# Two weight chunks reduced before the first softmax, value rows placed from other queues, other warm-up counts and other banks for the late queries

## The edit

The maxima and constants of weight chunks 0 and 1 move ahead of the softmax of tile 0 on VectorE, and each later chunk moves one tile earlier. GpSimd issues no value placement: ScalarE issues the first 4 and SyncE the other 8. GpSimd takes chunk 1 directly after chunk 0, and the remainder of the projection weights behind it; ScalarE copies their upper part earlier. The warm-up steps go from 48, 44, 20 to 76, 24, 16. The late queries use banks 0 and 2 instead of 0 and 1, with the waits of the scores to suit. The reciprocal of the softmax sums stands between the two halves of a chunk's maxima, and the preparations of the first feed-forward rows move to later tiles.

```diff
-        xam = sb("xam", [P, XB], F32)
+        xam = sb("xam", [P, 2, XB], F32)
...
-        W_BANK, W_START_BANK = 3, 7
+        W_BANK, W_START_BANK = 3, T1_BANKS[TILES - 1]
...
-        WQ_AT = {0: 2, 1: 3, 2: 4, 3: 5, 4: 6, 5: 7}
+        WQ_AT = {0: (2, 3), 1: (4,), 2: (5,), 3: (6,), 4: (7,)}
         NORM_AT = {3: 0, 4: 1, 5: 2, 6: 3}
-        PREP_AT = {4: 0, 5: 1, 6: 2, 7: 3}
+        PREP_AT = {5: (0,), 6: (1, 2), 7: (3,)}
+        Q_BANKS = (0, 2)
         T3_AT = {5: 0, 6: 1}
-        WARM_UP = (48, 44, 20)
-        LAST_EARLY, AM_FIRST = 3, 2
+        ACT_PLACES = 4
+        WARM_UP = (76, 24, 16)
+        XAM_FIRST, AM_FIRST = 2, 2
...
@@ SyncE, place_values
-                for c, r, k, n, h, slot in runs[0::2]:
+                for c, r, k, n, h, slot in runs[ACT_PLACES:]:
                     sp.dma_start(vals[r:r + n, c, slot], v_rows[k:k + n, h]).then_inc(vals_placed, 16)
...
@@ GpSimd
-            def place_values():
-                pool.wait_ge(v_rows_ready, 1)
-                for c, r, k, n, h, slot in runs[1::2]:
-                    nc.gpsimd.dma_start(vals[r:r + n, c, slot], v_rows[k:k + n, h]).then_inc(vals_placed_pool, 16)
...
             split_b()
-            place_values()
             quantize_weights(0)
+            quantize_weights(1)
             pool.wait_ge(wp_hi_ready, 1)
             nc.gpsimd.tensor_tensor(wp_lo[:], wp_raw, wp_hi[:].bitcast(F32), ALU.subtract).then_inc(wp_lo_ready, 1)
-            quantize_weights(1)
...
@@ ScalarE
             nc.scalar.copy(v_rows[0:KEYS, :, :, 0:HD], bank[V_BANK][0:KEYS, :].rearrange("k (f h d) -> k h f d", f=2, h=HH)
                            ).then_inc(v_rows_ready, 1)
+            act.wait_ge(v_rows_ready, 1)
+            act.wait_ge(zeroed, 7)
+            for c, r, k, n, h, slot in runs[:ACT_PLACES]:
+                nc.scalar.dma_start(vals[r:r + n, c, slot], v_rows[k:k + n, h]).then_inc(vals_placed_act, 16)
             exponentials(0, 0, 1)
...
                 evacuate_probs(t, 3)
                 if last:
                     gelu(0, 3)
+                if t == 0:
+                    act.wait_ge(wp_loaded, 16)
+                    nc.scalar.copy(wp_hi[:], wp_raw).then_inc(wp_hi_ready, 1)
                 if more:
                     exponentials(t + 1, 0, 2)
                 if t == 0:
-                    act.wait_ge(wp_loaded, 16)
-                    nc.scalar.copy(wp_hi[:], wp_raw).then_inc(wp_hi_ready, 1)
                     exponentials(t + 1, 2, 1)
                 for g in Q_AT.get(t, ()):
-                    evacuate_q(1, g, g % 2)
+                    evacuate_q(1, g, Q_BANKS[g % 2])
...
@@ VectorE
+            def invert_sums(t):
+                dve.wait_ge(av_done, 2 * t + 2)
+                at_least(dve, o_ready, t)
+                nc.vector.reciprocal(sums, av[:, :, :, HD]).then_inc(rz_ready, 1)
+
             def normalize_o(t):
-                dve.wait_ge(av_done, 2 * t + 2)
-                sums = rz[:].rearrange("p (b h) -> p b h", b=2)
-                nc.vector.reciprocal(sums, av[:, :, :, HD]).then_inc(rz_ready, 1)
                 dve.wait_ge(rz_ready, t + 1)
...
                 dve.wait_ge(wchunk_loaded[c % 2][hf], 16 * (c // 2 + 1))
-                if c == 1:
-                    dve.wait_ge(xn_lo_ready, TILES)
+                at_least(dve, wchunk_mag, c)
...
+            def prepare_x(t):
+                maxima_x(t)
+                exponents_x(t)
+                constants_x(t)
...
             lower_q(0, 1, 1)
+            weight_maxima(0, 0)
+            weight_maxima(0, 1)
+            scale_weights(0)
             bias_added(0, 0)
             maxima(0, 0)
-            for hf in range(2):
-                weight_maxima(0, hf)
+            weight_maxima(1, 0)
             lower_q(0, 2, 2)
-            scale_weights(0)
+            weight_maxima(1, 1)
+            scale_weights(1)
             lower_q(0, 3, 3)
...
             lower_xn(QT + 3)
-            weight_maxima(1, 0)
-            weight_maxima(1, 1)
-            scale_weights(1)
             for t in range(TILES):
...
-                if t in PREP_AT:
-                    s = PREP_AT[t]
-                    maxima_x(s)
-                    exponents_x(s)
-                    constants_x(s)
+                first, *others = PREP_AT.get(t, (None,))
+                if first is not None:
+                    prepare_x(first)
...
-                if t in WQ_AT:
-                    weight_maxima(WQ_AT[t], 0)
+                chunk, *more_chunks = WQ_AT.get(t, (None,))
+                if chunk is not None:
+                    weight_maxima(chunk, 0)
+                invert_sums(t)
+                if chunk is not None:
+                    weight_maxima(chunk, 1)
                 normalize_o(t)
-                if t in WQ_AT:
-                    weight_maxima(WQ_AT[t], 1)
-                    scale_weights(WQ_AT[t])
+                if chunk is not None:
+                    scale_weights(chunk)
+                for c in more_chunks:
+                    weight_maxima(c, 0)
                 for g in Q_AT.get(t, ()):
-                    lower_q(1, g, g % 2)
+                    lower_q(1, g, Q_BANKS[g % 2])
+                for c in more_chunks:
+                    weight_maxima(c, 1)
+                    scale_weights(c)
...
                 lower_o(t)
+                for i in others:
+                    prepare_x(i)
...
@@ TensorE
-                pe.wait_ge(q_lo_ready, 2 * hf + 2 if t == 0 else G if t == 1 else G + 2 if t == 2 else 2 * G)
+                pe.wait_ge(q_lo_ready, 2 * hf + 2 if t == 0 else G if t == 1 else G + 1 + hf if t == 2 else G + 3 + hf if t == 3 else 2 * G)
...
             transpose_xn(QT + 2)
+            pe.wait_ge(wchunk_mag, 2)
             transpose_xn(QT + 3)
...
-                    pe.wait_ge(vals_placed, 16 * len(runs[0::2]))
-                    pe.wait_ge(vals_placed_pool, 16 * len(runs[1::2]))
+                    pe.wait_ge(vals_placed, 16 * len(runs[ACT_PLACES:]))
+                    pe.wait_ge(vals_placed_act, 16 * ACT_PLACES)
                     pe.wait_ge(xn_lo_ready, TILES)
                 elif t + 1 < TILES:
                     if t - 1 in WQ_AT:
-                        pe.wait_ge(wchunk_mag, WQ_AT[t - 1] + 1)
-                    if t - 1 in PREP_AT:
-                        pe.wait_ge(x_mag, PREP_AT[t - 1] + 1)
+                        pe.wait_ge(wchunk_mag, WQ_AT[t - 1][-1] + 1)
+                    if t == TILES - 2:
+                        pe.wait_ge(x_mag, 1)
...
-                if t == 0:
-                    pe.wait_ge(wchunk_mag, 2)
                 products(t, 2)
                 products(t, 3)
...
                 for g in Q_AT.get(t, ()):
-                    queries(1, g, g % 2)
+                    queries(1, g, Q_BANKS[g % 2])
```

More of the change, by code:

```diff
@@ L189, in xattn_ffn @@
         bias_loaded = [sem(f"bias_loaded{i}") for i in range(2)]
-        vals_placed, vals_placed_pool = sem("vals_placed"), sem("vals_placed_pool")
+        vals_placed, vals_placed_act = sem("vals_placed"), sem("vals_placed_act")
         wq_hi_ready, wq_lo_ready = sem("wq_hi_ready"), sem("wq_lo_ready")
@@ L452, in _ @@
                     rstd2((t - 3) // 2)
-                if t in PREP_AT:
-                    quantize_x(PREP_AT[t])
-                if t in WQ_AT:
-                    quantize_weights(WQ_AT[t])
+                for i in PREP_AT.get(t, ()):
+                    quantize_x(i)
+                for c in WQ_AT.get(t, ()):
+                    quantize_weights(c)
             def quantize_hidden(t, hf):
@@ L674, in maxima @@
                                         AX_X, ALU.max, negate=True).then_inc(max_ready, 1)
+            sums = rz[:].rearrange("p (b h) -> p b h", b=2)
+            def invert_sums(t):
+                dve.wait_ge(av_done, 2 * t + 2)
+                at_least(dve, o_ready, t)
+                nc.vector.reciprocal(sums, av[:, :, :, HD]).then_inc(rz_ready, 1)
             def normalize_o(t):
-                dve.wait_ge(av_done, 2 * t + 2)
-                sums = rz[:].rearrange("p (b h) -> p b h", b=2)
-                nc.vector.reciprocal(sums, av[:, :, :, HD]).then_inc(rz_ready, 1)
                 dve.wait_ge(rz_ready, t + 1)
@@ L730, in x_maxima @@
             def x_maxima(t):
-                return xam_early if t < LAST_EARLY else xam[:] if t == LAST_EARLY else xam_late
+                return xam_early if t < XAM_FIRST else xam[:, t % 2, :] if t < XAM_FIRST + 2 else xam_late
             def maxima_x(t):
@@ L1092, in _ @@
                     pe.wait_ge(xq_t_ready, 2)
-                    pe.wait_ge(x_mag, LAST_EARLY)
+                    pe.wait_ge(x_mag, XAM_FIRST)
                     start_hidden(0, (0, 1))
```

## What the kernel has to compute

```python
def block_quant(v, m_bits, bk):              # m_bits 3, bk 32
    vb = v.reshape(*lead, K // bk, bk)
    amax = jnp.max(jnp.abs(vb), axis=-1, keepdims=True)
    scale = jnp.exp2(jnp.floor(jnp.log2(jnp.maximum(amax, 2.0 ** -126))) - m_bits)
    return (jnp.round(vb / scale) * scale).reshape(v.shape)

def lowprec_linear(x, w, b):
    return jnp.einsum('bsk,nk->bsn', block_quant(x), block_quant(w)) + b

# x (4, 2048, 512), ctx (4, 77, 512), attn_bias (4, 16, 2048, 77), 16 heads of 32
q = (layernorm(x) @ wq.T) / 32 ** 0.5        # then split into heads
k, v = ctx @ wk.T, ctx @ wv.T
x = x + softmax(q @ k.T + attn_bias) @ v @ proj_w.T + proj_b
h = gelu(lowprec_linear(layernorm(x), w_fc, b_fc))       # 2048 wide
out = x + lowprec_linear(h, w_proj, b_proj)
```

## Where the time went without the edit

| what | before |
|---|---|
| median of 3 executions | 204.67 us (204.66 to 205.4) |
| profiled execution, its own time | 205.88 us |
| its span on the slowest core (all cores) | 204.1 us (200.9 to 204.1) |
| granted TensorE clock, slowest core (all cores) | 0.964 (0.964 to 0.992) |
| TensorE busy | 183.2 us, 90% |
| VectorE busy | 152.6 us, 75% |
| GpSimd busy | 135.3 us, 66% |
| ScalarE busy | 97.7 us, 48% |
| chain that ended last | PE 64%, VectorE 17%, issue 13% |
| granted clock, 8 to 25 us | 0.80 |
| granted clock, 42 to 50 us and 50 to 55 us | 0.75 and 0.71 |

### Its profile

One profiled execution on the slowest core, in us unless ns is written; L12 is line 12 of the kernel. 1 busy time (PEld: TensorE's weight loads), 2 busy tenths in 40 slices (PEclk: granted clock), 3 DMA queues, 4 the chain that ended last, 5 costly groups with the idle time before them and its releaser, 6 DMA issues.

```text
span 204.1 us, 4043 instructions; the slowest of 8 cores (200.9 to 204.1 us)
## 1 busy us (share of the span) xinstructions
PE 183.2 (90%) x1084; PEld 129.8 (64%) x1096; DVE 152.6 (75%) x270; ACT 97.7 (48%) x245; POOL 135.3 (66%) x135
## 2 busy tenths in 40 slices
PE   5499999969978999998979799999959999999993
PEld 5399858958767788787768685855424444444451
DVE  1677978699466559997998956698888889877831
ACT  2025415577346347567757678532805254153130
POOL 6450516860999995699979998550877967847440
PEclk9859999995899999999999999999999999999998
DMA  5999999139106999999993223022053262483521
GB/s 137 250 310 338 314 277 310 36 103 269 64 7 198 267 274 247 170 298 257 173 251 86 55 51 53 3 51 51 2 104 69 37 154 51 103 118 92 154 88 67
DMA packets 42375, 30.30 MB, mean 148 GB/s; under 512 B 33535, under 2 KB 34675, under 8 KB 42355
## 3 DMA queue, kind: packets, MB, share of 16 engines
q1 hardware_dynamic: 42163, 29.98, 59.4%
q0 software_dynamic: 192, 0.08, 0.2%
HBM read 19.91 MB, written 2.12 MB: 108 GB/s over the span
## 4 chain that ended last, share of the span: by engine, by line
PE 64%; DVE 17%; issue 13%; ACT 2%; DMA 2%; DVEq 1%; POOL 0%; SPq 0%; ACTq 0%; POOLq 0%
PE psum L1019 12%; PE psum L994 10%; PE psum L949 5%; PE psum L906 4%; PE psum L909 4%; PE psum L913 4%; PE psum L1028 3%; PE psum L938 3%; DVE psum L707 3%; DVE prob L663 2%; PE psum L896 2%; PE psum L966 2%; DMA x_all<-x 2%; PE psum L972 2%; PE psum L967 2%
## 5 line engine op out<-in xcount | busy, mean ns | idle before, releaser
L500 ACT ACTIVATE prob<-prob,nmx 128x77 f32<-128x77 f32 x128 | 34.0, 349 | 4.3 <-DVE nmx L672 4.3
L391 POOL TENSOR_TENSOR hid<-hid,hmag 128x1024 f32<-128x1024 f32 x16 | 30.6, 1915 | 6.1 <-DVE hmag L718 6.1
L467 POOL TENSOR_TENSOR hq<-hid,hmag 128x512 bf16<-128x512 f32 x24 | 24.7, 1048 | 12.8 <-DVE hid L773 12.5
L530 ACT ACTIVATE psum<-psum 128x512 f32<-128x512 f32 x32 | 18.6, 584 | 28.8 <-PE psum L994 28.7
L394 POOL TENSOR_TENSOR hq<-hid,hmag 128x1024 bf16<-128x1024 f32 x16 | 30.7, 1917 | 2.3
L994 PE MATMUL psum<-wfc_t,xn 128*128 128x512 bf16 x128 | 30.3, 380 | 0.0
L1019 PE MATMUL psum<-wpj_t,prob 128*128 128x512 bf16 x125 | 28.9, 379 | 0.3
L949 PE MATMUL psum<-pairs 124*128 124x66 f32 (+1 forms) x160 | 21.4, 279 | 2.1 <-DVE hmag L718 1.0
L949 PEld LDWEIGHTS psum<-pairs 124*128 124x128 f32 x160 | 20.2, 199 | 3.1 <-issue 2.9
L1019 PEld LDWEIGHTS psum<-wpj_t,prob 128*128 128x128 bf16 x128 | 12.5, 98 | 14.8
L994 PEld LDWEIGHTS psum<-wfc_t,xn 128*128 128x128 bf16 x128 | 11.5, 98 | 13.6 <-issue 2.3
(11 more groups left out here) (116 smaller groups left out, 355.7 us busy)
## 6 DMA issues: line engine op xcount, KB each, us to landing
bias_in<-bias SPq DMA_DIRECT2D x8, 616.0 KB, 6.5
hid<-w_fc SPq DMA_DIRECT2D x8, 512.0 KB, 8.4
hid<-w_proj SPq DMA_DIRECT2D x8, 512.0 KB, 5.4
x_all<-x SPq DMA_DIRECT2D x8, 256.0 KB, 7.8
out<-x_all SPq DMA_DIRECT2D x8, 256.0 KB, 2.3
wfc_t<-wk SPq DMA_DIRECT2D x1, 1024.0 KB, 9.4
wpj_t<-wq SPq DMA_DIRECT2D x2, 512.0 KB, 11.4
wfc_t<-wv SPq DMA_DIRECT2D x1, 1024.0 KB, 12.2
```

The costliest lines, as they stand in the source:

```text
L391: nc.gpsimd.tensor_tensor(w, w, magic, ALU.add).then_inc(wchunk_sum, 1)
L467: nc.gpsimd.tensor_tensor(by_block(hq[:, t % 2, part], XB), by_block(hid_slot[t % 3][:, part], XB), spread(hmag[:, t % 2, k * XB:(k + 1) * ...
L500: last = nc.scalar.activation(part, part, ACT.Exp, bias=nmx[:, t % 2, h:h + 1])
L530: nc.scalar.activation(u_bank(t, k), u_bank(t, k), ACT.Gelu).then_inc(gelu_ready, 1)
```

## Timing with the edit

Change in run time: +8.8%.

The changed kernel takes 224.04 us (221.72 to 225.31, four executions) where the kernel before takes 205.03: ratio 1.088, 95% interval 1.077 to 1.099. It is 9% slower. Executions that took longer than the others at a lower granted clock are left out of the ratios.

The account below looks back on a forecast made before the run. TensorE, in program order, was taken to set the pace in the first 60 us. Gains 1.4 + 0.4 + 1.0 + half of 2.0 + 0.6 = 4.4 us gave 200.3 us, 8 in 10 between 196.8 and 204.6.

Parts of the forecast that it names:

- Later tiles keep TensorE over 90% busy, so the gain passes through: Tiles after the first: TensorE stays over 90% busy, so the summed 4.4 us gain reaches the end.
- VectorE, with chunks 2 and 3 in this tile, may take half of it back: 0.6 us: First tile: banks 0 and 2 remove most of the 1.18 us wait before the next scores; 0.6 us gain left.
- this way to the other side: First tile: chunk 3's load late, query remainders queue, TensorE at half clock; costs some 6 us, near 206.5; slower 0.11.
- 2.0 us at the key products: Start: new warm-up counts and earlier second transposes bring key products 2.0 us sooner; about 1.4 us survive to first attention products.
- the terms ahead of them (1.4, 0.4 and 1.0): Before the late queries: start gain 1.4 us, chunk 1's constants wait gone 0.4, VectorE's next bias sooner 1.0.
- the forecast counted 1.0: First tile, late queries: full clock if denser work keeps it, 2.0 us more, of which half was counted.

## Review

### Why the prediction was wrong

Forecast were 200.3 us, 4.4 us less than the 204.7 known of the kernel before; measured were 224.0, against 205.0. The main cause is that two pieces of work were moved, in the lists of engines that run in order, to places where TensorE must wait for them: the preparation of the first feed-forward rows (their maxima, constants and quantization), one tile later, and weight chunk 3, one tile earlier. On the eight cores the first costs 10.4 to 11.9 us between tiles 4 and 6, the second 5.5 to 8.1 us between tiles 0 and 1. With both put back, and all else of the change kept, the kernel takes 200.96 us (ratio to before 0.980, 0.976 to 0.985). With the preparation alone put back it takes 211.2 us, with the chunks alone 213.9.

**The step that failed first: "Later tiles keep TensorE over 90% busy, so the gain passes through".** The forecast followed the change to tile 1, took the later tiles as they had been, and so put the move of the preparation at nothing without a reason. But the change also moves the preparation of the rows from tiles 4 and 5 to tiles 5 and 6, while TensorE transposes them at tiles 5 and 6 as before. So in each of these tiles TensorE waits for a chain that starts in the same tile: VectorE's bias additions, maxima and constants, then two GpSimd operations. GpSimd's and VectorE's rows in the timeline of the changed kernel:

```profile
111.63 1.91 POOL L390 TENSOR_TENSOR hq<-hid,hmag 128x1024 bf16<-128x1024 f32 x1
...
111.86 0.17 DVE L746 TENSOR_SCALAR xmag<-psum 128x16 f32<-128x16 f32 x1
...
114.83 1.05 POOL L418 TENSOR_TENSOR xn<-xn,xmag 128x512 f32<-128x512 f32 x1
116.02 1.05 POOL L421 TENSOR_TENSOR xn<-xn,xmag 128x512 bf16<-128x512 f32 x1
```

and TensorE's, with the idle time before each:

```profile
117.21 0.59 PE L995 MATMUL psum<-ident_bf,xn 128*128 128x128 bf16 x4 [6.17 <-POOL xn L421]
...
132.21 0.59 PE L995 MATMUL psum<-ident_bf,xn 128*128 128x128 bf16 x4 [3.14 <-POOL xn L421]
```

In tile 5 the constants are there at 112.0 us, but GpSimd is at chunk 7 until 113.5 and then does the norms' constants. Letting GpSimd take the rows first shortened the 6.17 us wait to 3.60, and the kernel took 221.6 us; the rest is the chain, which VectorE starts too late. The low clock adds to the waits: from 117.2 us to the next transposes of attention rows 5.5 us pass, where the same stretch took 3.2 us before the change. In all, tiles 4 to 6 take 31.2 to 32.6 us on the eight cores instead of 20.8, and 18.9 with the preparation back.

**The mis-sized term: "VectorE, with chunks 2 and 3 in this tile, may take half of it back: 0.6 us".** Tile 0 to 1 takes 22.4 to 25.0 us instead of 16.9: 5.5 to 8.1 us lost, not 0.6 gained. The forecast named this way to the other side, a late load of chunk 3 with the query remainders queued behind it, and priced it at some 6 us; it was near on that price and wrong to hold it unlikely. Chunk 3's halves can be loaded only as GpSimd finishes those of chunk 1, at 43.4 and 47.3 us, and SyncE, which works through a list too, gets to them only 3.6 and 2.8 us later, behind transposing DMAs and the next bias load. In the timeline of the changed kernel SyncE issues the halves of chunk 3, and VectorE uses them:

```profile
44.67 1.54 SPq L298 DMA_TRANSPOSE wfc_t<-hq  x1
...
46.31 0.54 SPq L273 DMA_DIRECT2D bias_in<-bias  x1
46.95 0.39 SPq L285 DMA_DIRECT2D hid<-w_fc  x1
...
50.06 0.54 SPq L285 DMA_DIRECT2D hid<-w_fc  x1
...
54.29 1.23 DVE L708 TENSOR_REDUCE psum<-hid 128x32 f32<-128x1024 f32 x1 [2.28 <-DMA hid<-w_fc]
...
55.43 1.28 DVE L652 TENSOR_TENSOR wq_lo<-psum,q_hi 128x512 fp32r<-128x512 f32 x2
56.66 1.23 DVE L708 TENSOR_REDUCE psum<-hid 128x32 f32<-128x1024 f32 x1
```

Issued at 46.95 us, the first half is used at 54.29, 7.3 us later, and VectorE stood ready for it from 52.0. In the kernel before, whose chunk 3 is issued at 59.98 us, it was 4.0 us. The DMA engines are busy throughout the stage from 48 to 60 us, with 269 GB/s, where the kernel before moves 110 in the same stretch and 147 from 59 to 64 us; that this is what makes the load slow is argued and not tried, and an earlier place in SyncE's list was not tried either. The first remainder's input was there at 52.4 us, and it begins at 55.43, behind the maxima that wait for the load. The Trainium skill, Perfetto Trace Analysis, section "Tensor Engine Instruction (MATMUL, LD_WEIGHTS)", says that VectorE, ScalarE and GpSimd work strictly in the order of their queues; this trace agrees, by those 3 us. But another order on VectorE does not help: with both remainders ahead of the chunk, TensorE waited 7.50 us for the chunk's constants and the kernel took 212.4 us, against 211.2 with them between the chunk's halves (the preparation put back in both). What binds is the load, and TensorE's wait for that chunk before the second half of the scores.

**The term that was right for one core only: "2.0 us at the key products".** With the new warm-up counts alone the kernel before takes 205.5 us against 205.1, no difference (ratio 0.999 to 1.004). The half clock at the start was read from the slowest core of one execution, where the key products began at 17.63 us; five of its eight cores began them at 15.2 to 15.7 us without any change, and the new counts leave 17.20 us on one core.

**What was right, and what came right by luck.** The late queries run at full clock (1.17 us for four, 2.05 before), and most of the bank wait goes where chunk 3 is not in the way: tile 0 to 1 takes 15.8 to 16.2 us with the chunks put back, 0.6 to 1.1 us less than before, where 0.6 were forecast. The wait for chunk 1's constants left tile 0, but it was moved and not removed: TensorE meets it earlier, for 1.3 to 2.1 us instead of 1.0. The parts that stay when preparation and chunks are put back gave 4.0 us together, close to the 4.4 forecast for them, but by other terms. The late queries begin at 45.3 to 47.6 us on the eight cores instead of 45.8 to 48.2: the last core gains 0.6 us there, where the terms ahead of them (1.4, 0.4 and 1.0) come to 2.8. They then take 5.7 us on that core instead of 7.8, and the forecast counted 1.0 for these 2.1. Tiles 4 to 6 gave 1.1 us (19.6 us), which the forecast did not have. So the nearness of the two sums is luck. How the 4 us divide among the warm-up counts, the value placement, the early chunks and the banks was not tried, but for the warm-up counts alone, which gave nothing.

### What to carry to other kernels

Where every engine works through its own list in order, moving a producer is safe only if its turn still ends before its consumer's turn on the other engine: for each moved item write down the tile of its producer, of its consumer, when its input buffer comes free and when the engine that issues the load gets to it, also in stages that the change seems not to touch. Filling an engine's idle time with work whose load cannot have landed turns idle time that cost nothing into a wait on the critical engine, and in this case the low clock behind the wait made it dearer. Before a loss is counted as recoverable, read it on all cores.

### What the runs showed of the hardware

The granted clock at the start differs between cores and executions of the same instructions. The changed kernel and the one with both edits put back have the same TensorE instructions up to the key products, and these begin at 14.71 to 16.25 us in one and, on seven of eight cores, at 16.08 to 17.17 us in the other. Eight of these instructions, the second pair of transposes, take 1.08 to 1.16 us on seven cores of the one and 1.42 to 1.94 us on six cores of the other. The waits in the middle were dearer than their length: where two waits of 3.2 us in all stand between tiles 0 and 1, the interval grew by 7.2 us on the slowest core, and the granted clock stood at 0.64 of full speed in the 15 us behind them, a mixture of the levels 1.2 and 2.4 GHz.
